# Half of the second attention's values computed as fp32 products in the opening of an eight-core decoder layer

## Chip, cores and metric

The kernel runs on all 8 cores of one Trainium2 chip. The time of a run is the device time of the slowest core, in microseconds (us). Each core computes one of the 8 batches; the cores share only the memory from which the weights come, and every core reads all of the weights.

## What is computed

One decoder layer on `x` (8 batches, 256 tokens, 1024 features), with a context `ctx` of the same shape:

```python
x = x + attn(layernorm(x))              # causal, 32 query heads, 8 key/value heads of 32, rotary positions
x = x + xattn(layernorm(x), ctx, ctx)   # Q = h@Wq+bq; K = ctx@Wk+bk; V = ctx@Wv+bv; softmax; y@Wo+bo
x = x + ffn(layernorm(x))               # activations quantised per 128-block to fp8, scaled weight matrix
```

The part that the change touches is the product `V = ctx@Wv+bv` of the second attention: 256 tokens by 1024 features times 1024 by 256. It depends on inputs alone, on nothing that the first attention computes.

## The kernel before

Everything is written by hand for one core: each engine has a straight program of its own, and semaphores join them. There is no scheduler; the order of a program is the order of its text and of a few tables of slots.

**Precision.** TensorE multiplies in the fast fp32r form, in three products: each operand is split into a high part and a low part, and `product` (L844 to L848) issues high x high, low x high and high x low. So each weight chunk (128 x 1024 numbers, 512 KB) has to land (SyncE's DMA queue, L393), to be rounded to its high part by ScalarE (`split_hi`, L503 in the profile, since that is the line of the copy helper), and to be subtracted to its low part by GpSimd (`split_lo`, L363). The chunks use a ring of 11 places, and SyncE loads a chunk into a place as soon as the chunk before it in that place has been used up (`load_up_to`).

**Chunks.** There are 48: for each attention two of K, eight of Q, two of V and eight of O, and eight of the feed-forward matrix. `CHUNK_NAMES` is the order in which TensorE uses them. Names such as `K0.1` mean matrix K of attention 0, chunk 1. A K or Q chunk gives 128 output features (8 steps over the 1024 input features, each step three products, each 256 columns wide). A V chunk holds four of the eight steps for both token tiles, so it gives 8 steps of three products.

**Opening.** SyncE issues the four pieces of `x`, then K0.0, K0.1, two rotary tables, then chunks Q0.0, V0.0, Q0.1, V0.1 and on. VectorE computes the norm of `x`; TensorE meanwhile runs 84 warm-up products (L868), transposes the normed `x` (L875) and the bias rows (L1073), runs 16 more warm-up products, waits until the transposed halves have been split (`ht_hi` by ScalarE at L516, `ht_lo` by VectorE at L661), and projects K0.0, K0.1 (`project`), then enters `timeline(0)`, whose first step is Q0.0. ScalarE's order here is: high parts of K0.0 and K0.1, four transposed halves, bias rows, high parts of chunks 2 to 5 (Q0.0, V0.0, Q0.1, V0.1, the constant `HI_FIRST` = 6), and only then the high part of the first key tile (`tile_high("K0.0")`, L525). VectorE rotates that tile in its PSUM bank (`tile_rotate`, L669 to L672), and after ScalarE's high part takes its low part (`tile_low`, L680), which frees PSUM bank 4. Q0.0 is accumulated in the same bank 4, so TensorE's first product of Q0.0 waits for this.

**Timeline.** Each attention is a software pipeline of slots; one slot is one step of three products of a Q chunk, and by offsets from a table the slot also issues score maxima, their transposes, scores, products with the probabilities and sums, copies of key tiles, value steps and output steps.

**Transition.** After attention 0's output products, TensorE projects K1.0 and K1.1 from the split context (`ct`), then all of chunk V1.0 (8 steps, into banks 6 and 7), with the transposes of the second token tile of the normed stream (`transpose_in("h", 1)`) put in before step `H1_AT` = 2 of them. Then it waits until all four halves h0 to h3 have been split, and enters `timeline(1)`: one step of Q1.0, the copied keys of K1.0 (L936, which needs banks 0 to 3: those of h2, h3, K1.0 and K1.1), three steps, the copied keys of K1.1, and so on. V1.1 is projected at slots 15, 16 and 23. At slot 25 VectorE adds the bias `bv_sb` while it copies the sums out of PSUM (L698).

**GpSimd** splits chunks 0 to 25 in order, with the context's own split among them, then adds the output bias to the residual (L484), then splits on.

## Time and profile before

| | |
|---|---|
| runs, median (lowest to highest) | 251.1 us (251.03 to 252.0), 3 runs |
| the profiled execution's own time | 251.03 us |
| its span on the slowest core (core 5) | 249.2 us; the eight cores 248.5 to 249.2 us |
| TensorE matmul, weight loads | 94%, 78% of the span |
| VectorE, ScalarE, GpSimd | 58%, 46%, 61% |
| granted TensorE clock, all cores | 0.998 to 1.000 |
| HBM read | 28.22 MB |

The span runs from the first to the last instruction of one core; the device time of the same execution is 1.8 us longer, for what lies around it. Busy shares say how full an engine is, not what it waits for; matmul records overlap, so the distance between the starts of two of them is what one costs, not the printed duration (which holds the pipeline's latency).

### The profile page before, as it was taken

The page shows a single profiled execution, that of the slowest core. Times are in us where ns is not written, and L with a number is a line of the kernel's source. Part 1 is how long each engine was busy: PE and PEld are TensorE (multiplying, and loading weights), DVE is VectorE, ACT ScalarE, POOL GpSimd, SP SyncE. Part 2 cuts the span into 40 slices and gives each one's busy share as a digit, 9 for nine tenths or more (in the row PEclk, how much of TensorE's full clock was granted, in tenths as well). Part 3 has the DMA queues.
Part 4 walks back from the last instruction along what each step waited for, and adds up shares of the span by engine and source line. Part 5 has one row for each costly group of instructions (what it writes and reads, how often), then busy time and mean ns, then how long its engine had stood idle before and what let it go on. Part 6 is the DMA issues. An engine that isn't in the chain of part 4 may idle for free.

```text
span 249.2 us, 6130 instructions; the slowest of 8 cores (248.5 to 249.2 us)
## 1 busy us (share of the span) xinstructions
PE 233.9 (94%) x2597; PEld 195.4 (78%) x2597; DVE 144.0 (58%) x291; ACT 113.5 (46%) x180; POOL 150.8 (61%) x82
## 2 busy tenths in 40 slices
PE   1979999999999989999999999999999999989994
PEld 1969988888889767678999887778876767868783
DVE  3635655568676772373734466675675237999332
ACT  2284532544766544505259536777665752010000
POOL 5099673157699733005269999888997995050500
PEclk9999999999999999999999999999999999999999
DMA  6999809851122200019960459122216020000022
GB/s 143 294 330 337 292 4 249 266 187 46 45 87 84 87 4 3 0 40 272 330 203 3 137 193 281 70 84 88 84 20 239 7 80 0 3 0 0 0 87 84
DMA packets 9119, 29.66 MB, mean 119 GB/s; under 512 B 1146, under 2 KB 1540, under 8 KB 9092
## 3 DMA queue, kind: packets, MB, share of 16 engines
q1 hardware_dynamic: 8496, 28.22, 36.4%
q10 hardware_dynamic: 596, 1.05, 1.1%
q8 instruction: 21, 0.34, 0.5%
q14 instruction: 6, 0.05, 0.1%
HBM read 28.22 MB, written 1.05 MB: 117 GB/s over the span
## 4 chain that ended last, share of the span: by engine, by line
PE 78%; DVE 11%; DMA 4%; issue 2%; ACT 2%; POOL 1%; SPq 1%; DVEq 0%
PE acc L846 14%; PE acc L847 12%; PE acc L848 12%; PE acc L1022 11%; PE heads L962 6%; PE heads L1007 6%; DMA w_raw<-in_chunks 4%; PE heads L848 3%; PE heads L846 3%; PE heads L847 3%; DVE mx L773 3%; PE heads L936 1%; PE heads L997 1%; PE acc L976 1%; PE heads L967 1%
## 5 line engine op out<-in xcount | busy, mean ns | idle before, releaser
L363 POOL TENSOR_TENSOR w_lo<-w_raw,w_hi 128x1024 fp32r<-128x1024 f32 x43 | 102.1, 2397 | 61.9 <-ACT w_hi L503 55.0
L503 ACT ACTIVATE w_hi<-w_raw 128x1024 fp32r<-128x1024 f32 x43 | 44.5, 1058 | 5.9 <-POOL w_raw L453 2.7
L846 PE MATMUL acc<-ht_hi,w_hi 128*128 128x256 f32 x144 | 43.3, 301 | 1.6 <-DVE ht_lo L661 1.6
L773 DVE TENSOR_REDUCE mx<-heads 128x4 fp32r<-128x1024 f32 (+1 forms) x32 | 33.5, 1088 | 15.7 <-PE heads L962 9.2
L847 PE MATMUL acc<-ht_hi,w_lo 128*128 128x256 f32 x144 | 40.6, 282 | 0.0
L848 PE MATMUL acc<-ht_lo,w_hi 128*128 128x256 f32 x144 | 40.6, 282 | 0.0
L846 PEld LDWEIGHTS acc<-ht_hi,w_hi 128*128 128x128 f32 x144 | 27.4, 190 | 6.1 <-issue 5.0
L847 PEld LDWEIGHTS acc<-ht_hi,w_lo 128*128 128x128 f32 x144 | 27.5, 191 | 0.2
L848 PEld LDWEIGHTS acc<-ht_lo,w_hi 128*128 128x128 f32 x144 | 27.5, 191 | 0.0
L543 ACT ACTIVATE probs_a<-heads 128x1024 f32<-128x1024 f32 (+1 forms) x16 | 13.8, 915 | 17.9 <-PE heads L1013 13.0
L543 ACT ACTIVATE probs_b<-heads 128x1024 f32<-128x1024 f32 (+1 forms) x16 | 13.8, 916 | 11.1 <-PE heads L1013 7.6
L846 PE MATMUL acc<-w_hi,on_hi 128*128 128x512 f32 x41 | 17.3, 422 | 0.3 <-DVE on_lo L792 0.3
L962 PE MATMUL heads<-keys,part 32*128 32x256 f32 (+1 forms) x384 | 15.5, 290 | 1.1 <-issue 0.8
L847 PE MATMUL acc<-w_hi,on_lo 128*128 128x512 f32 x41 | 16.1, 392 | 0.0
L848 PE MATMUL acc<-w_lo,on_hi 128*128 128x512 f32 x41 | 16.0, 391 | 0.0
L1007 PE MATMUL heads<-part,keys 32*128 32x256 f32 (+1 forms) x384 | 15.6, 283 | 0.0
L962 PEld LDWEIGHTS heads<-keys,part 32*128 32x128 f32 x384 | 12.6, 184 | 3.6 <-issue 2.9
L792 DVE TENSOR_TENSOR on_lo<-acc,on_hi 128x256 fp32r<-128x256 f32 x16 | 6.7, 422 | 14.8 <-ACT on_hi L560 14.8
L868 PE MATMUL acc<-identb 128*128 128x128 bf16 x132 | 10.2, 250 | 5.4 <-POOL ones_r L434 5.4
L1007 PEld LDWEIGHTS heads<-part,keys 32*128 32x128 f32 x384 | 13.7, 185 | 1.1
L868 PEld LDWEIGHTS acc<-identb 128*128 128x128 bf16 x132 | 9.7, 115 | 5.4 <-POOL ones_r L434 5.4
L846 PE MATMUL heads<-w_hi,on_hi 128*128 128x512 f32 x35 | 13.7, 393 | 0.0
(213 smaller groups left out, 487.0 us busy)
## 6 DMA issues: line engine op xcount, KB each, us to landing
w_raw<-in_chunks SPq DMA_DIRECT2D x43, 512.0 KB, 6.1
xres<-in_x SPq DMA_DIRECT2D x4, 256.0 KB, 4.7
c_raw_lo<-in_ctx SPq DMA_DIRECT2D x2, 512.0 KB, 8.9
out_x<-xres ACTq DMA_DIRECT2D x4, 256.0 KB, 2.4
bo_sb<-in_bo SPq DMA_DIRECT2D x1, 512.0 KB, 7.7
c_raw_hi<-in_chunks SPq DMA_DIRECT2D x1, 512.0 KB, 7.7
c_raw_lo<-in_chunks SPq DMA_DIRECT2D x1, 512.0 KB, 8.5
h_raw_hi<-in_chunks SPq DMA_DIRECT2D x1, 512.0 KB, 6.6
```

The costliest lines, as they stand in the source:

```text
L363: tensor_tensor(lo, raw_place(c), hi.bitcast(FP32), ALU.subtract).then_inc(lo_split[PLACE[c]], 1)
L503: return nc.scalar.activation(dst, src, ACT.Copy)
L543: nc.scalar.activation(probs[n % 2][:, kt, :, q0:S], by_block_of_heads[:, :, kt, q0:S], ACT.Exp, scale=SCALE).then_inc(exp_done, 1)
L773: nc.vector.reduce_max(mx[n % 2][:, qt, :].rearrange("p (g d) -> p g d", d=HD)[:, :, 0], by_block_of_heads[:, :, qt, 0:nk], AX.X).then_inc ...
L792: nc.vector.tensor_tensor(on[1][:, u, :], obank[n % 2], on[0][:, u, :].bitcast(FP32), ALU.subtract).then_inc(on_lo, 1)
L846: high = nc.tensor.matmul(dst, left[0], right[0], start=first, stop=False)
L847: nc.tensor.matmul(dst, left[1], right[0], start=False, stop=False)
L848: return high, nc.tensor.matmul(dst, left[0], right[1], start=False, stop=last)
L868: nc.tensor.matmul(acc[WARM_BANK][:, 0:P], identb[:, :], identb[:, :], start=True, stop=True)
L962: last = nc.tensor.matmul(by_block_of_heads[:, g, qt, 0:nk], q[rows, a, qt * P:(qt + 1) * P], keys[rows, u, b, 0:nk], start=i == 0 and not ...
L1007: last = nc.tensor.matmul(by_block_of_heads[:, g, kt, q0:S], left, right, start=causal and i == 0 and kt == 0, stop=(i == 3 and kt == 1) i ...
L1022: last = nc.tensor.matmul(dst[HD * g:HD * (g + 1), q0:S], left(kt), probs[n % 2][:, kt, g, q0:S], start=kt == 0, stop=kt == 1, tile_positi ...
```

## The change

- The chunk V1.0 leaves the ring. It is loaded right behind K0.0, with the first half of the context ahead of it, into `v1_raw` (memory that the first attention's output uses later). The second half of the context is loaded where both were.
- `early_values`: in the opening, after the bias rows' transpose, TensorE multiplies the raw fp32 context by the raw fp32 chunk, 4 steps for each of the two token tiles, 8 matmuls in all, into banks 6 and 7. The 16 warm-up products there are dropped. VectorE copies the two results to `v1_half` in SBUF, ahead of the rotation of K0.0.
- ScalarE splits K0.1 after the transposed halves of `x` and the bias rows, not before.
- In the transition the 8 steps of V1.0 are gone. The transposes of h2 and h3 stand before step 6 (`H1_AT`) of K1.1, and the waits for the split halves now stand in `project` at step 0 (h0, h2) and step 4 (h1, h3) of Q1.0. ScalarE and VectorE have their pieces in a matching order (h2 and h3 before K1.1's tile).
- V1.1 starts its banks anew with step 4. GpSimd adds the value bias to `v1_half` (a 128 x 512 addition) once, before the output bias, and at slot 25 VectorE adds `v1_half` in place of the bias.

```diff
-               + [f"K1.{i}" for i in range(K_CHUNKS)] + ["V1.0", "Q1.0", "Q1.1", "V1.1"]
+               + [f"K1.{i}" for i in range(K_CHUNKS)] + ["Q1.0", "Q1.1", "V1.1"]
...
+CHUNKS = len(CHUNK_NAMES)
+CHUNK_NAMES.append("V1.0")
...
-H0_AT, H1_AT = 5, 2
+H0_AT, H1_AT = 5, 6
...
-WARM_UP = {"before x": 84, "x": 16, "before y": 0, "y": 16}
+WARM_UP = {"before x": 84, "x": 0, "before y": 0, "y": 16}
...
+            load_up_to(CHUNK["K0.0"])
+            load_context(0)
+            sp.dma_start(v1_raw[:, :], chunks[CHUNK["V1.0"]]).then_inc(v1_in, 16)
             load_up_to(CHUNK["K0.1"])
...
             load_up_to(CTX_AFTER)
-            for i in range(2):
-                sp.dma_start(c_raw[1][:, i, :], ctx[:, i, :]).then_inc(ctx_in, 16)
+            load_context(1)
...
+            pool.wait_ge(v1_kept, TT)
+            nc.gpsimd.tensor_tensor(v1_half[:, :, :], v1_half[:, :, :], bv_sb[:, :].unsqueeze(1).to_broadcast([P, TT, KV]),
+                                    ALU.add).then_inc(v1_biased, 1)
...
-            for c in range(K_CHUNKS):
-                split_hi(act, scalar_copy, c)
+            split_hi(act, scalar_copy, CHUNK["K0.0"])
...
-            for c in range(K_CHUNKS, HI_FIRST):
+            for c in range(CHUNK["K0.1"], HI_FIRST):
                 split_hi(act, scalar_copy, c)
...
-                    copied = nc.vector.tensor_tensor(v_sb[:, tt, :], bank(use)[:, 0:KV], bv_sb[:, :], ALU.add)
+                    dve.wait_ge(v1_biased, 1)
+                    copied = nc.vector.tensor_tensor(v_sb[:, tt, :], bank(use)[:, 0:KV], v1_half[:, tt, :], ALU.add)
...
+            for tt in range(TT):
+                use = f"early{tt}"
+                wait_full(dve, use)
+                nc.vector.tensor_copy(v1_half[:, tt, :], bank(use)[:, 0:KV]).then_inc(v1_kept, 1)
+                dve.wait_ge(v1_kept, tt + 1)
+                dve.sem_inc(acc_out[BANK[use]], 1)
...
+                if name == "Q1.0" and k % (KT // 2) == 0:
+                    for tt in range(TT):
+                        wait_drained(pe, f"h{2 * tt + k // (KT // 2)}")
...
+            def early_values():
+
+                pe.wait_ge(ctx_in[0], 16)
+                pe.wait_ge(v1_in, 16)
+                for tt in range(TT):
+                    use = f"early{tt}"
+                    dst = take_bank(use)
+                    for k in range(KT // 2):
+                        last = nc.tensor.matmul(dst[:, 0:KV], kt_view(c_raw[1][:, 0, :], T)[:, k, tt * P:(tt + 1) * P],
+                                                kt_view(v1_raw[:, :], KV)[:, k, :], start=k == 0, stop=k == KT // 2 - 1)
                     last.then_inc(acc_full[BANK[use]], 1)
...
+            early_values()
             warm_up("x")
...
                 for k in range(KT):
+                    if i == K_CHUNKS - 1 and k == H1_AT:
+                        transpose_in("h", 1)
                     project(f"K1.{i}", k, ct)
-            for n in range(KT):
-                if n == H1_AT:
-                    transpose_in("h", 1)
-                project_values(1, n, ct)
-            for i in range(2 * TT):
-                wait_drained(pe, f"h{i}")
             timeline(1)
```

**The order on ScalarE in the opening.** From the norm to the first key tile (`w_hi0` is the high part of K0.0, `w_hi1` of K0.1, `w_hi2` to `w_hi5` of Q0.0, V0.0, Q0.1, V0.1; `part0` is the first key tile's high part). Before:

```order
L503 ACTIVATE w_hi0<-w_raw0_55 128x1024 [waits raw_in_R0]
L503 ACTIVATE w_hi1<-w_raw1_56 128x1024 [waits raw_in_R1]
L516 ACTIVATE ht_hi<-heads 128x4x128 [waits acc_full0]
...
L574 ACTIVATE bias_sb<-acc4 128x10 [waits acc_full4]
L503 ACTIVATE w_hi2<-w_raw2_57 128x1024 [waits bias_ready,raw_in_R2]
...
L503 ACTIVATE w_hi5<-w_raw5_60 128x1024 [waits raw_in_R5]
L525 ACTIVATE part0<-acc4 128x256 [waits rotated]
```

Now:

```order
L519 ACTIVATE w_hi0<-w_raw0_56 128x1024 [waits raw_in_R0]
L532 ACTIVATE ht_hi<-heads 128x4x128 [waits acc_full0]
...
L589 ACTIVATE bias_sb<-acc4 128x10 [waits acc_full4]
L519 ACTIVATE w_hi1<-w_raw1_57 128x1024 [waits bias_ready,raw_in_R1]
L519 ACTIVATE w_hi2<-w_raw2_58 128x1024 [waits raw_in_R2]
...
L519 ACTIVATE w_hi5<-w_raw5_61 128x1024 [waits raw_in_R5]
L541 ACTIVATE part0<-acc4 128x256 [waits rotated]
```

K0.1's split moved behind the bias rows; the first key tile still stands behind the split of V0.1 (`w_hi5`), the sixth chunk.

**The order on SyncE's queue in the opening**, as it is now (before, `w_raw1` stood right behind `w_raw0`, and neither `c_raw_lo` nor `v1_raw` was there):

```order
L408 DMA xres<-in_x 128x512 x4
L399 DMA w_raw0_56<-in_chunks 128x1024
L403 DMA c_raw_lo_52<-in_ctx 128x1024
L411 DMA v1_raw_53<-in_chunks 128x1024
L399 DMA w_raw1_57<-in_chunks 128x1024
L414 DMA cos_sb<-in_cos 128x256
L414 DMA sin_sb<-in_sin 128x256
L399 DMA w_raw2_58<-in_chunks 128x1024
```

Two transfers of 512 KB stand ahead of K0.1 and of all that follows.

**The order on TensorE in the transition**, from the last steps of K1.1 (`w_hi10`) to the copied keys (`part2`), as it is now:

```order
L895 MATMUL heads<-ident,xn_55 128x128 [waits acc_out0,xn_ready]
...
L895 MATMUL heads<-ident,xn_55 128x128 [waits acc_out1]
...
L866 MATMUL heads<-ct_hi,w_hi10 128x256
...
L868 MATMUL heads<-ct_lo,w_hi10 128x256
L866 MATMUL acc4<-ht_hi,w_hi0 128x256 [waits acc_out0,acc_out4,lo_split_R0]
L867 MATMUL acc4<-ht_hi,w_lo0 128x256
L868 MATMUL acc4<-ht_lo,w_hi0 128x256
L972 MATMUL heads<-part2,pick 128x512 [waits acc_out0,lo_ready,hi_ready]
L972 MATMUL heads<-part2,pick 128x512 [waits acc_out1]
```

Behind the transposes stand six products of K1.1 and then Q1.0's first, which waits for h0 and h2; before, six products of V1.0 stood ahead of the transposes and eighteen behind them.

## Rows read from the trace of the kernel before

**Rows 1.** The page, chain that ended last, share of the span by engine.

```profile
PE 78%; DVE 11%; DMA 4%; issue 2%; ACT 2%; POOL 1%; SPq 1%; DVEq 0%
```

**Rows 2.** Timeline, TensorE, opening (start us, duration us, instruction, count, [idle before]).

```profile
14.24 1.07 PE L868 MATMUL acc<-identb 128*128 128x128 bf16 x16
16.90 0.36 PE L846 MATMUL acc<-ht_hi,w_hi 128*128 128x256 f32 x1 [1.59 <-DVE ht_lo L661]
...
22.92 0.36 PE L846 MATMUL acc<-ht_hi,w_hi 128*128 128x256 f32 x1
```

**Rows 3.** Windows, core 5, opening (busy by engine; PEclk, DMA share, GB/s last).

```profile
10.00:14.00 4.00, 4.00 (x59) 3.92 (x56) 1.97 (x5) 2.58 (x4) 1.81 (x1) 1.00 1.04 345
14.00:17.00 3.00, 1.41 (x20) 1.16 (x19) 2.48 (x4) 2.87 (x7) 3.00 (x3) 1.00 0.97 328
17.00:23.00 6.00, 5.97 (x49) 5.79 (x50) 2.14 (x7) 3.19 (x4) 6.00 (x3) 1.00 1.00 334
```

**Rows 4.** Timeline, ScalarE, opening: K0.0's split, V0.1's, the first key tile.

```profile
10.20 1.06 ACT L503 ACTIVATE w_hi<-w_raw 128x1024 fp32r<-128x1024 f32 x1 [0.39 <-DMA w_raw<-in_chunks]
...
19.75 1.06 ACT L503 ACTIVATE w_hi<-w_raw 128x1024 fp32r<-128x1024 f32 x1 [0.20 <-DMA w_raw<-in_chunks]
...
21.87 0.39 ACT L525 ACTIVATE part<-acc 128x256 fp32r<-128x256 f32 x1 [1.06 <-DVE acc L672]
```

**Rows 5.** Waits, whole span: ScalarE's for landings (us in total, times, longest).

```profile
ACT w_hi L503 <- DMA w_raw<-in_chunks: 2.6, 4, 1.2
```

**Rows 6.** Timeline, VectorE, opening: low halves of `x`, K0.0's rotation begins, its low part.

```profile
14.05 2.48 DVE L661 TENSOR_TENSOR ht_lo<-heads,ht_hi 128x512 fp32r<-128x512 f32 x4 [2.01 <-ACT ht_hi L516]
20.12 0.42 DVE L669 SCALAR_TENSOR_TENSOR rope_c<-acc,sin_sb 128x256 f32<-128x256 f32 x1 [3.58 <-PE acc L848]
...
22.29 0.42 DVE L680 TENSOR_TENSOR part<-acc,part 128x256 fp32r<-128x256 f32 x1 [0.45 <-ACT part L525]
```

**Rows 7.** Timeline, TensorE, the transition.

```profile
119.79 0.28 PE L846 MATMUL heads<-ct_hi,w_hi 128*128 128x256 f32 x1
...
126.27 1.04 PE L875 MATMUL heads<-ident,xn 128*128 128x128 f32 x8
127.06 0.36 PE L846 MATMUL acc<-w_hi,ct_hi 128*128 128x256 f32 x1
...
129.29 0.28 PE L846 MATMUL acc<-ht_hi,w_hi 128*128 128x256 f32 x1
...
129.65 1.09 PE L936 MATMUL heads<-part,pick 128*128 128x512 f32 x4
```

**Rows 8.** Timelines, VectorE and ScalarE, the transition: the norm, h2 and h3.

```profile
123.54 0.82 DVE L654 TENSOR_SCALAR xn<-xres,mv,rstd 128x1024 f32<-128x1024 f32 x1
...
126.90 1.09 ACT L516 ACTIVATE ht_hi<-heads 128x512 fp32r<-128x512 f32 x2 [0.63 <-PE heads L875]
...
127.53 1.29 DVE L661 TENSOR_TENSOR ht_lo<-heads,ht_hi 128x512 fp32r<-128x512 f32 x2 [0.74 <-ACT ht_hi L516]
```

**Rows 9.** Timeline, GpSimd, after the transition: the output bias.

```profile
131.38 4.77 POOL L484 TENSOR_TENSOR xres<-xres,bo_sb 128x1024 f32<-128x1024 f32 x2
```

**Rows 10.** Timeline, TensorE, fp32 products with the probabilities, attention 1.

```profile
150.57 1.07 PE L1022 MATMUL acc<-probs_a,v_sb 128*32 128x256 f32 x16
151.46 1.05 PE L1022 MATMUL acc<-probs_a,ones 128*32 128x256 f32 x16
```

**Rows 11.** The line of the transposes: their weight loads (ns min/median/max, starts).

```profile
L875 PEld LDWEIGHTS heads<-ident,xn x40: 137/140/143, 12.2 to 237.4; 128*128 128x128 f32 x40
```

**Rows 12.** Timeline, ScalarE of core 2: V0.1's split, the first key tile.

```profile
20.55 1.06 ACT L503 ACTIVATE w_hi<-w_raw 128x1024 fp32r<-128x1024 f32 x1 [0.19 <-DMA w_raw<-in_chunks]
21.51 0.36 ACT L525 ACTIVATE part<-acc 128x256 fp32r<-128x256 f32 x1
```

**Rows 13.** The cores: spans and mean granted clock.

```profile
core 2: 248.8 us, clock 0.998
...
core 5: 249.2 us, clock 0.999
```

More of the change, by code:

```diff
@@ L58 @@
 PLACE, _ring = [], 0
-for _name in CHUNK_NAMES:
+for _name in CHUNK_NAMES[:CHUNKS]:
     if _name[0] == "F" and int(_name[2:]) in F_PLACE:
@@ L82 @@
 USE_BANK = ([(f"x{i}", i) for i in range(2 * TT)]
-            + [("rows", 4), ("K0.0", 4), ("K0.1", 5), ("V0.0", 6), ("V0.1", 7)]
+            + [("rows", 4), ("early0", 6), ("early1", 7), ("K0.0", 4), ("K0.1", 5), ("V0.0", 6), ("V0.1", 7)]
             + [(f"K0.{i} {g}", g) for i in range(K_CHUNKS) for g in range(G)]
@@ L261, in decoder_layer @@
         x_in = [sem(f"x_in{i}") for i in range(2 * TT)]
-        ctx_in = sem("ctx_in")
+        ctx_in = [sem(f"ctx_in{i}") for i in range(2)]
+        v1_in = sem("v1_in")
+        v1_kept = sem("v1_kept")
+        v1_biased = sem("v1_biased")
         raw_in = {p: sem(f"raw_in_{p}") for p in PLACES}
@@ L439, in split_context @@
             def split_context():
-                pool.wait_ge(ctx_in, 32)
+                for i in range(2):
+                    pool.wait_ge(ctx_in[i], 16)
+                    wait_full(pool, f"early{i}")
                 raw = c_raw[1][:, :, :].rearrange("p h d -> p (h d)")
@@ L818, in _ @@
             normalise(NORM["h"] + 1)
-            for i in range(K_CHUNKS):
-                tile_low(f"K1.{i}")
+            tile_low("K1.0")
             for half in range(2):
                 transposed_low("h", 1, half, ht)
+            tile_low("K1.1")
             timeline(1)
@@ L901, in project_values @@
                 w = weights(name, KV) if n % KT == 0 else [kt_view(h, KV) for h in place(CHUNK[name])]
-                dst = take_bank(use) if k == 0 else bank(use)
+                first = 0 if attn == 0 else KT // 2
+                dst = take_bank(use) if k == first else bank(use)
                 high, last = product(dst[:, 0:KV], [h[:, k, tt * P:(tt + 1) * P] for h in of_t],
-                                     [h[:, kk, :] for h in w], k == 0, k == KT - 1)
+                                     [h[:, kk, :] for h in w], k == first, k == KT - 1)
                 if n % KT == 0:
@@ L907, in project_values @@
                 if k == KT - 1:
+                    last.then_inc(acc_full[BANK[use]], 1)
+            def early_values():
[7 more added lines that the diff above has]
+                                                kt_view(v1_raw[:, :], KV)[:, k, :], start=k == 0, stop=k == KT // 2 - 1)
                     last.then_inc(acc_full[BANK[use]], 1)
```

19 lines of the change are left out of this document (10 added, 9 removed).

## The prediction

> **What bounds the kernel now.** I read the page first, for the chain of waits: TensorE carries 78% of it [rows 1]. So work taken off TensorE where it runs without a gap is time saved, and work put on it where it waits anyway is free. The change does both, so I then read two places instruction by instruction, in the timelines of the engines: the opening, and the transition between the attentions.
>
> In the opening TensorE ends its transposes at 14.2 us, runs 16 warm-up products, idles 1.59 us and starts K0.0 at 16.90, when the last low half is there [rows 2]. Q0.0 begins at 22.92. The 48 products between take 0.12 us each (5.8 us), so there is hardly a wait. The queue is full: from 10 to 23 us the DMA engines are busy without a break, at 328 to 345 GB/s [rows 3]. ScalarE's split of V0.1, the sixth chunk, starts at 19.75 on its landing; it is done at 20.81, and then ScalarE waits 1.06 us for VectorE, which rotates K0.0 [rows 4]. So the first key tile is bound by the rotation, with 1.06 us to spare on the side of the landings.
>
> In the transition TensorE runs from 119.79 to 129.65 without a gap [rows 7]: K1.0 and K1.1 (48 products), six of V1.0, 8 transposes, eighteen of V1.0, three of Q1.0, copied keys.
>
> The profiled execution took 251.03 us with a span of 249.2; the median of the runs is 251.1, 0.1 above it. What a measurement of this kernel can tell from no change is about 0.5%, here 1.26 us.
>
> **Transition: what is removed.** 24 products leave. Eighteen of them lie between 127.06 and 129.29, 0.12 us each [rows 7], so 24 are 2.9 us. Not all comes back, because V1.0 covered the splitting of h2 and h3. The transposes now stand behind 42 products: 119.79 + 42 x 0.12 = 124.8. Their input is ready at 123.54 + 0.82 = 124.36 [rows 8], so they don't wait. ScalarE's first half starts 0.63 us behind them (126.27 to 126.90), VectorE's 1.26 us (127.53), and VectorE takes 1.29 us for two [rows 7, 8]. So h2 is split 1.91 us behind the transposes, at 126.7, and h3 at 127.4. From VectorE's last low half (14.05 + 2.48 = 16.53) to the first product that needs it (16.90) are 0.37 us [rows 2, 6], so Q1.0's step 0 starts at 127.1. TensorE would be ready at 124.8 + 0.8 (transposes) + 6 x 0.12 = 126.4: a new wait of 0.7 us. Queued behind the waiting product are the copied keys, which need bank 1 (h3) and bank 3, K1.1's tile, which now stands behind h3 on both engines: ScalarE until 127.1, VectorE until 127.9. The copied keys start 0.36 us behind Q1.0's step 0 (129.29 to 129.65), at 127.5, the fourth of them 0.7 us later, at 128.2: free by a hair. Gain: 129.65 - 127.5 = **2.1 us**, with 1.1 (another microsecond of waits in this chain) and 2.9 (no wait at all) as ends.
>
> **Transition: the rest.** ScalarE loses a split of 1.06 us and GpSimd one of 2.4; both wait there anyway. GpSimd gains an addition of 128 x 512: two of 128 x 1024 take 4.77 us [rows 9], so it is 1.2 us. It stands ahead of the split of Q1.2, which started at 136.15 before; V1.1's split, ahead of it, now comes over 4 us earlier, and TensorE asks 2.1 us earlier. Price 0; without that cover it would be at most 1.2 us. VectorE's addition at slot 25 keeps its shape: 0.
>
> **Opening: the fp32 products.** The trace has fp32 matmuls of 256 columns only in tiles of 32 weight columns, four side by side. 16 records are four tiles, two steps, two records to a matmul, so four rows one behind the other; they take 151.46 - 150.57 = 0.89 us [rows 10], 0.22 a record and 0.445 a matmul. With 128 weight columns nothing runs side by side: 8 x 0.445 = 3.6 us. Upper end: a weight load of 0.14 us [rows 11] that is not hidden, 16 x 0.36 = 5.8 us. I take 3.6, because the transposes, fp32 with 128 weight columns too, take 0.79 us for eight (126.27 to 127.06), less than their loads in sequence. Are the data there? K0.0 is split at 10.20 on its landing [rows 4]; 1.05 MB more at 345 GB/s take 3.0 us, so both pieces are there at 13.2. The products run from 14.24 to 17.8, and K0.0 starts at 17.8: **+0.9 us** if nothing else were late. The warm-up products lay in the wait and give nothing back. VectorE's two copies fall between 16 and 18.5, before the rotation (20.12 + 0.9): 0. ScalarE splits K0.1 by 16.7, GpSimd has its low part at 19.1, TensorE asks at 20.7: 0.
>
> **Opening: the landings.** All that follows K0.0 lands behind 1.05 MB more, at 334 GB/s [rows 3] 3.1 us. V0.1 is then split from 22.9 to 23.95, and the first key tile is queued behind it on ScalarE, though its rotation would be over at 21.87 + 0.9 = 22.8. So the tile comes at 23.95 in place of 21.87, and its low part and Q0.0's first product follow at their old distance (21.87, 22.29, 22.92 [rows 2, 4, 6]): Q0.0 starts 2.1 us later, at 25.0. TensorE would be ready at 23.8 and waits 1.2 us. The 0.9 us of the fp32 products is inside the 2.1, not on top: the opening costs **2.1 us** on the profiled core. The Trainium skill, DMA: Bandwidth & Descriptors, section Specifications, puts the limit of one core's share of HBM at about 358 GB/s; by that figure, an estimate, the delay would be 2.9 us and the cost 1.9.
>
> Core 2 split V0.1 at 20.55 and had no slack [rows 12]: there 20.55 + 3.1 + 1.06 - 21.51 = 3.2 us. Nothing later in attention 0 gives this back, as every later wait there is counted from TensorE's own products.
>
> **Sum.** Core 5: 249.2 + 2.1 - 2.1 = 249.2. Core 2: 248.8 + 3.2 - 2.1 = 249.9 [rows 13]. The slowest core counts: 249.9 + 1.8 around the span = 251.7; as landings scatter I take 251.5. What TensorE saves in the transition is lost in the opening to the queue.
>
> **Rivals.**
> 1. *The landings don't bind.* If V0.1's split doesn't hold the first key tile, the opening costs only 0.9 us: 251.1 - 1.2 = 249.9. For it: the 1.06 us of slack. Against it: four of ScalarE's splits waited for a landing, all with the engines full [rows 5, 3]. Chance 0.17.
> 2. *The fp32 products are dear.* At 5.8 us K0.0 starts at 20.0 and Q0.0 at 26.0, 3.1 us late on every core: 251.1 + 1.0 = 252.1. It decides from 4.8 us on; below that the landings cover it. Chance 0.08.
> 3. *The clock falls; the kernel ends slower.* Before Q0.0 TensorE now idles about 1.3 us, on core 2 about 2.4. The granted clock stayed at 1.00, the 2.4 GHz level, across the idle of 1.59 us [rows 2, 3]. If it fell to 1.2 GHz, products would stand 0.24 us apart in place of 0.12; held for the 36 products of Q0.0 and V0.0's first steps, that is 4.3 us: 251.5 + 4.3 = 255.8. It decides from an idle longer than the 1.59 us seen. Chance 0.05. The Trainium skill, TensorE: Matmul & The Clock Gate, section Why this matters for your kernels, warns that long idle gaps between bursts of matmuls bring the half clock back; by that rule the kernel ends slower, and the trace's one gap here did not reach it.
> 4. *The transition gives less.* If h2 or bank 3 come 1 us later than worked out, 252.5. For it: the chain h2, h3, K1.1's tile has under 0.3 us of room. Against it: every step of it is taken from rows. Chance 0.12.
>
> **How the numbers follow.** The forecast has the remaining 0.58, and its own range is 250.5 to 252.3. With rival 1 below and 2 and 4 above, the range is 249.8 to 252.6; left out are rival 3 and the edges. Faster by over 0.5% (under 249.8) is half of rival 1 and a piece of the forecast, where the transition gives 2.9: 0.13. Slower (over 252.4) is rival 3, half of 4, part of 2, and landings later than core 2's: 0.20. Within: 0.67.
>
> **What would show it.** Right: early products from 14.3 us, 0.22 us a record, K0.0 at 17.8; V0.1's split on ScalarE at about 22.9, ended by a DMA, the first key tile right behind it, and Q0.0 at about 25.0 after over 1 us of idle; in the transition an idle of about 0.7 us ahead of Q1.0, and 7.7 us from K1.0's first product to the copied keys (before: 9.86). Wrong: Q0.0 within 1 us of 22.92, or a first key tile that waits for VectorE; records 0.3 us apart; a granted clock under 1 between 23 and 30 us.

## The result, and the profile after

The changed kernel took 266.96 us (median of 4, 266.46 to 268.39) beside 251.55 us before (4, 251.03 to 253.09): a ratio of 1.060, 95% interval 1.052 to 1.069. It is slower by 15.4 us, where 251.5 us was forecast.

**The clock.** The first view to read is the cores of the profiled execution (266.46 us): span and mean granted clock [before: rows 13].

```profile
core 0: 264.2 us, clock 0.886
...
core 2: 264.7 us, clock 0.885
...
core 4: 248.1 us, clock 1.000
core 5: 248.8 us, clock 1.000
core 6: 264.3 us, clock 0.885
core 7: 264.2 us, clock 0.886
```

Six cores ran at about 0.885 and took 264.2 to 264.7 us; cores 4 and 5 kept 1.000 and took 248.1 and 248.8, which is 0.4 to 0.5 us less than they took before (248.6 and 249.2). One program, one execution: the instructions alone did not cost 16 us. Which chip these executions ran on is not on record. Five executions are on record, and each has two pairs of cores or more at 0.883 to 0.887, always in whole pairs (0 and 1, 2 and 3, 4 and 5, 6 and 7). One of them, at 269.6 us, is not in the median.

Where the clock was lost is in the windows of core 0 (columns: stretch, length, busy time and count of TensorE's matmuls, weight loads, VectorE, ScalarE, GpSimd; then granted clock, DMA share, GB/s):

```profile
17.00:20.00 3.00, 3.00 (x23) 2.87 (x22) 0.42 (x1) 1.45 (x2) 2.33 (x2) 1.00 1.01 339
20.00:21.00 1.00, 1.00 (x10) 1.00 (x9) 0.00 (x0) 0.79 (x2) 1.00 (x1) 0.85 0.98 311
21.00:180.00 159.00, 157.69 (x1709) 135.32 (x1712) 86.01 (x179) 74.09 (x118) 93.17 (x40) 0.81 0.41 123
180.00:185.00 5.00, 5.00 (x95) 3.75 (x87) 3.45 (x5) 2.96 (x5) 4.19 (x2) 0.95 0.01 2
185.00:245.00 60.00, 58.17 (x568) 44.36 (x561) 39.95 (x81) 26.95 (x43) 38.59 (x20) 1.00 0.19 54
```

The same stretch of core 5: 1935 matmul records in place of 1709, at 1.00.

```profile
21.00:180.00 159.00, 155.02 (x1935) 131.68 (x1937) 95.88 (x195) 84.29 (x134) 106.80 (x46) 1.00 0.43 130
```

The clock fell between 20 and 21 us while TensorE was busy 3.00 of 3.00 us and 1.00 of 1.00: no idle stands before it. It fell to 0.81 of full speed, which is neither of the levels 1.2 and 2.4 GHz (0.50 and 1.00), stayed there to about 181 us, and came back. What 0.81 costs a product is in the timeline of core 0, K1.0 (start, duration, ...):

```profile
132.94 0.30 PE L866 MATMUL heads<-ct_hi,w_hi 128*128 128x256 f32 x1
...
136.14 0.30 PE L866 MATMUL heads<-ct_hi,w_hi 128*128 128x256 f32 x1
```

The second is the 24th product behind the first: 0.1333 us each, beside 0.120 on core 5 (42 products from 121.58 to 126.61 below). So 161 us at 0.81 hold what takes 161 x 0.120 / 0.1333 = 145 us at 1.00. The loss is 16 us by this ruler (an estimate, as other forms of product stretch otherwise), and that is also the difference of the spans in this execution, some 264.4 beside 248.5. It is not 19% of 161, because the distance of two products does not follow the clock all the way: at 0.50 it is 0.213 us (run e2 below), which would make 0.107 at 1.00, and it is 0.12.

**The steps of the prediction, on the undisturbed core.** TensorE of core 5, opening [before: rows 2] and transition [before: rows 7]:

```profile
14.62 0.23 PE L1109 MATMUL acc<-ident,bias_rows 10*128 10x10 f32 x1
14.77 3.72 PE L942 MATMUL acc<-v_raw,c_raw_lo 128*128 128x256 f32 x16
18.14 0.47 PE L866 MATMUL acc<-ht_hi,w_hi 128*128 128x256 f32 x1
...
24.70 0.36 PE L866 MATMUL acc<-ht_hi,w_hi 128*128 128x256 f32 x1 [0.46 <-DVEq L701]
...
121.58 0.28 PE L866 MATMUL heads<-ct_hi,w_hi 128*128 128x256 f32 x1
...
126.61 1.04 PE L895 MATMUL heads<-ident,xn 128*128 128x128 f32 x8
...
128.83 0.35 PE L866 MATMUL acc<-ht_hi,w_hi 128*128 128x256 f32 x1 [0.47 <-DVE ht_lo L675]
...
129.25 1.08 PE L972 MATMUL heads<-part,pick 128*128 128x512 f32 x4
```

Sixteen records of the early values take 18.14 - 14.77 = 3.37 us, 0.21 each. Q0.0 starts at 24.70 (22.92 before). From K1.0 to the copied keys are 129.25 - 121.58 = 7.67 us (9.86 before). ScalarE of core 5 [before: rows 4]: V0.1's split waits for its landing, and the first key tile follows it.

```profile
22.71 1.06 ACT L519 ACTIVATE w_hi<-w_raw 128x1024 fp32r<-128x1024 f32 x1 [0.56 <-DMA w_raw<-in_chunks]
23.68 0.36 ACT L541 ACTIVATE part<-acc 128x256 fp32r<-128x256 f32 x1
```

Opening +1.78 and transition -2.19 make -0.4, and that is what the core gained. One sign came out smaller than forecast: ahead of Q0.0 TensorE idled 0.46 us, not over 1 us.

### The profile page after: what moved, and what is told of

It is laid out like the page before. It is cut to its first block, busy times and chain, and to the rows that moved or that the text cites. A ratio compares the mean times of both kernels' runs of the same rounds, so it can differ in the third digit from the quotient of the medians.

```text
span 264.7 us, 6089 instructions; the slowest of 8 cores (248.1 to 264.7 us)
## 1 busy us (share of the span) xinstructions
PE 251.2 (95%) x2573; PEld 209.8 (79%) x2573; DVE 144.7 (55%) x293; ACT 113.2 (43%) x179; POOL 149.1 (56%) x82
## 4 chain that ended last, share of the span: by engine, by line
PE 79%; DVE 8%; DMA 5%; SPq 3%; ACT 2%; POOL 1%; issue 1%; DVEq 0%
PE acc L866 14%; PE acc L868 12%; PE acc L867 12%; PE acc L1058 11%; PE heads L1043 6%; PE heads L998 6%; DMA w_raw<-in_chunks 5%; PE heads L868 3%; PE heads L867 3%; PE heads L866 3%; PE heads L972 2%; PE acc L1012 1%; PE heads L1033 1%; DVE mx L787 1%; SPq L399 1%; PE heads L1003 1%
## 5 line engine op out<-in xcount | busy, mean ns | idle before, releaser
L369 POOL TENSOR_TENSOR w_lo<-w_raw,w_hi 128x1024 fp32r<-128x1024 f32 x42 | 99.2, 2380 | 79.0 <-ACT w_hi L519 71.9
L866 PE MATMUL acc<-ht_hi,w_hi 128*128 128x256 f32 x144 | 46.1, 320 | 1.3 <-DVEq L701 1.0
L868 PE MATMUL acc<-ht_lo,w_hi 128*128 128x256 f32 x144 | 43.2, 300 | 0.0
L867 PE MATMUL acc<-ht_hi,w_lo 128*128 128x256 f32 x144 | 43.2, 300 | 0.0
L866 PEld LDWEIGHTS acc<-ht_hi,w_hi 128*128 128x128 f32 x144 | 30.7, 213 | 6.3 <-issue 5.1
L867 PEld LDWEIGHTS acc<-ht_hi,w_lo 128*128 128x128 f32 x144 | 31.0, 215 | 0.2
L868 PEld LDWEIGHTS acc<-ht_lo,w_hi 128*128 128x128 f32 x144 | 30.9, 215 | 0.0
L998 PE MATMUL heads<-keys,part 32*128 32x256 f32 (+1 forms) x384 | 17.2, 314 | 0.3 <-issue 0.3
L868 PE MATMUL heads<-w_lo,on_hi 128*128 128x512 f32 x35 | 14.3, 410 | 0.0
L867 PE MATMUL heads<-w_hi,on_lo 128*128 128x512 f32 x35 | 14.3, 409 | 0.0
```

The lines of the kernel that those rows point to most:

```text
L369: tensor_tensor(lo, raw_place(c), hi.bitcast(FP32), ALU.subtract).then_inc(lo_split[PLACE[c]], 1)
L866: high = nc.tensor.matmul(dst, left[0], right[0], start=first, stop=False)
L867: nc.tensor.matmul(dst, left[1], right[0], start=False, stop=False)
L868: return high, nc.tensor.matmul(dst, left[0], right[1], start=False, stop=last)
L998: last = nc.tensor.matmul(by_block_of_heads[:, g, qt, 0:nk], q[rows, a, qt * P:(qt + 1) * P], keys[rows, u, b, 0:nk], start=i == 0 and not ...
```

## The experiments

There are two main theories for the fall. **The burst** (theory A in the expectations below): eight fp32 products with real data, one behind the other, bring the clock down. **The idle**: the wait ahead of Q0.0, or the missing warm-up products, do. The expectations also weigh a theory B (some other part of the change does it) and a theory C (any opening in which TensorE has no idle does it). Lines of code in the diffs are TensorE's program unless said otherwise. Runs e1 to e8 were on one chip (14), where the kernel before took 251.2 us; each ratio is to the kernel before. The changed kernel itself was not run on chip 14, so e2, e3 and e4 are held against it through e1, which has its burst and its fall there.

### e1: the kernel before, with the burst alone

```diff
-            warm_up("x")
+            for tt in range(TT):
+                for k in range(KT // 2):
+                    nc.tensor.matmul(acc[6 + tt][:, 0:KV], xn[:, tt, k * P:(k + 1) * P], xres[:, tt, 0:KV],
+                                     start=k == 0, stop=k == KT // 2 - 1)
```

> The kernel before, with its 16 warm-up products of the opening replaced by 8 fp32 products (128 weight columns, 256 wide, normed x times x, results unused); no transfer, no split and nothing of the transition is touched. Theory A (the burst of 3.4 us of dense fp32 products is what brings the granted clock down to 0.81): the clock falls at about 20 us on most cores and stays there for some 160 us, so the time is 251.1 + 0.9 + about 16 = 266 to 269 us. Theory B (the clock falls because of something else in the change: two more transfers, TensorE without its idle in the transition): the clock stays at 1.00 and the time is 251.1 + 0.9 = 252.0 us (K0.0 begins 0.9 us later). Theory C (any opening of TensorE without its idle of 1.6 us brings it down): as A, and then e2 is at full clock too, since it keeps the idle; a later run separates A and C.

268.96 us (2), ratio 1.071 (1.069 to 1.073); all eight cores at 0.884 to 0.888. Windows of core 0:

```profile
17.00:20.00 3.00, 3.00 (x21) 2.82 (x20) 0.00 (x0) 2.48 (x3) 3.00 (x3) 1.00 1.01 324
20.00:21.00 1.00, 1.00 (x10) 1.00 (x9) 0.00 (x0) 0.47 (x1) 1.00 (x1) 0.96 1.03 344
21.00:180.00 159.00, 157.98 (x1705) 136.08 (x1707) 84.43 (x175) 70.67 (x113) 89.92 (x38) 0.81 0.41 121
180.00:185.00 5.00, 4.86 (x83) 3.89 (x83) 3.05 (x7) 4.10 (x5) 3.19 (x3) 0.97 0.31 105
```

Here no chunk is moved and no product leaves the transition. The fall is the changed kernel's, to the window. The 16 executions of the kernel before that ran beside it kept 0.997 or above. On this chip the burst is enough.

### e2: the changed kernel without its burst

```diff
-                    for k in range(KT // 2):
-                        last = nc.tensor.matmul(dst[:, 0:KV], kt_view(c_raw[1][:, 0, :], T)[:, k, tt * P:(tt + 1) * P],
-                                                kt_view(v1_raw[:, :], KV)[:, k, :], start=k == 0, stop=k == KT // 2 - 1)
+                    for k in range(KT):
+                        last = nc.tensor.matmul(dst[:, (k % 2) * P:(k % 2 + 1) * P], identb[:, :], identb[:, :],
+                                                start=True, stop=True)
```

> The changed kernel, with the 8 fp32 products replaced by 16 bf16 warm-up products into the same banks (so half of the second attention's values is left out); transfers, splits and transition are as in the changed kernel. Theory A: granted clock 1.00 on all cores. The time is then the sum of my prediction without the clock: the cores 4 and 5, which kept their clock in the changed kernel, lost 0.4 us of span (248.6 to 248.1, 249.2 to 248.8); here 250.6 us, 250.0 to 251.5. Theory B: clock 0.81, 266 us.

Half of the second attention's values is left out here: 16 small bf16 products stand in the burst's place. 252.37 us (7), ratio 1.004 (1.001 to 1.007), where 250.6 was expected; no window at 0.81. In the profiled execution core 3 took 250.8 us at a mean of 0.993, the others 247.9 to 249.1; in six of the seven executions one core or more was at 0.992 or 0.993. Its TensorE, timeline and windows:

```profile
25.09 0.35 PE L866 MATMUL acc<-ht_hi,w_hi 128*128 128x256 f32 x1 [2.82 <-DVEq L701]
...
26.99 0.41 PE L866 MATMUL acc<-ht_hi,w_hi 128*128 128x256 f32 x1
...
28.70 0.41 PE L868 MATMUL acc<-ht_lo,w_hi 128*128 128x256 f32 x1
```

```profile
22.00:25.00 3.00, 0.28 (x3) 0.07 (x1) 0.42 (x1) 1.99 (x3) 3.00 (x3) 1.00 1.02 333
...
26.00:29.00 3.00, 3.00 (x17) 3.00 (x16) 1.22 (x3) 1.33 (x2) 3.00 (x2) 0.51 0.97 339
29.00:30.00 1.00, 1.00 (x5) 0.82 (x5) 0.00 (x0) 0.42 (x1) 1.00 (x2) 0.76 1.12 377
```

Eight products take 28.70 - 26.99 = 1.71 us, 0.213 each. This is the prediction's rival 3, really there: with the burst gone, TensorE idles up to 2.8 us before Q0.0, and on one core the clock then went to the 1.2 GHz level for 3.5 us. It costs 2.5 us on that core, not 16, and recovers. So the two falls are two things, and the idle is not the cause of the long one.

### e3: the changed kernel with zeros as the moving operand

```diff
-                                                kt_view(v1_raw[:, :], KV)[:, k, :], start=k == 0, stop=k == KT // 2 - 1)
+                                                mx[0][:, :, :].rearrange("p a b -> p (a b)").bitcast(FP32), start=k == 0, stop=k == KT // 2 - 1)
```

> The changed kernel, with the moving operand of the 8 fp32 products taken from a tile of zeros (half of the second attention's values is left out); same instructions, same times of each. If the clock answers to the current that the products draw, zeros draw less and it stays at 1.00: 250.6 us. If it answers to the products being issued at all, it falls to 0.81 as in the changed kernel: 266 us.

Here too half of the second attention's values is left out. 250.92 us (8), ratio 1.001 (0.998 to 1.003). Its burst on core 0 (timeline) is 3.72 us long like the changed kernel's; behind it (windows) the clock is 1.00.

```profile
13.50 3.72 PE L942 MATMUL acc<-mx,c_raw_lo 128*128 128x256 f32 x16
```

```profile
20.00:21.00 1.00, 1.00 (x10) 1.00 (x10) 0.76 (x2) 0.70 (x2) 1.00 (x1) 1.00 1.01 385
21.00:180.00 159.00, 154.34 (x1940) 130.88 (x1941) 95.39 (x193) 84.77 (x134) 106.53 (x46) 1.00 0.42 129
```

Same instructions, same loads, same waits, other data: no fall on the chip on which e1's burst fell in both executions. So neither the moved chunks nor the order of instructions is enough; the data of the burst decide. The Trainium skill, TensorE: Matmul & The Clock Gate, section Seeing it yourself, describes such a third state: a peak-current limiter takes the clock to 13/16 (0.8125) once three cores of a die run dense matmuls, depends on the data, and all-zero operands don't trip it. The level (0.81) and the data dependence agree. Two of its statements don't fit these rows: there the whole die falls, while here cores 4 and 5 kept 1.00 beside 6 and 7 at 0.885; and by it the kernel before, TensorE busy 94% of the time on eight cores with real data, would run at 13/16, by an estimate from that page 251.1 x 0.1333 / 0.12 = some 279 us, while it ran at 0.998 to 1.000. The measurement decides.

### e4: all the work, the fp32 products spread

In the changed kernel one early product stands behind every second step of K0.0 and K0.1, and nothing in the wait before them:

```diff
-            early_values()
...
                 for k in range(KT):
                     project(f"K0.{i}", k, ht)
+                    if k % 2:
+                        early_value(4 * i + k // 2)
```

> The changed kernel's whole work, with the 8 fp32 products spread: one behind every second step of K0.0 and K0.1 (so each 0.43 us of fp32 stands between pieces of 0.72 us of fp32r), and VectorE's two copies behind the key tiles. Theory A in the form that the unbroken burst matters: clock 1.00. K0.0 then starts at 16.9 again and K0.1 ends 3.4 us later than there, at 26.1, so Q0.0 starts about 2.6 to 3.3 us later than before (25.5 to 26.2), and with 2.2 us back in the transition the time is 251.1 + 0.8 = 251.9 us, 251.2 to 252.6. In the form that the sum of work in the opening matters: clock 0.81 and 267 us.

253.65 us (4), ratio 1.010 (1.009 to 1.012). No 0.81 anywhere. What it costs is the idle that the burst had filled: on core 5 TensorE stands still from the bias rows (14.70) to K0.0, and then

```profile
14.70 0.23 PE L1112 MATMUL acc<-ident,bias_rows 10*128 10x10 f32 x1
16.97 0.36 PE L866 MATMUL acc<-ht_hi,w_hi 128*128 128x256 f32 x1 [2.04 <-DVE ht_lo L675]
```

```profile
18.00:21.00 3.00, 3.00 (x13) 2.73 (x12) 0.00 (x0) 1.75 (x2) 1.91 (x2) 0.51 1.03 332
21.00:22.00 1.00, 1.00 (x8) 0.97 (x6) 0.00 (x0) 0.80 (x2) 1.00 (x1) 0.76 1.01 320
```

the 1.2 GHz level for 3.5 us on six of eight cores (251.3 to 251.8 us; the two that kept 1.00: 249.3 and 249.6). That is why the time is over the expected 251.2 to 252.6. So the same work can be had without the long fall, in four executions of four. That it is the unbroken burst that counts is the likely reading; e4 also brings an idle ahead of K0.0 that the changed kernel does not have, though in each execution two or three cores kept 1.00 throughout.

### e5 and e6: half the burst, and a burst of fp32r

e5 is e1 with `for tt in range(1)`: four products. e6 puts 24 fp32r products, high x high, in the same place:

```diff
-            warm_up("x")
+            pe.wait_ge(hi_split["R0"], 1)
+            for k in range(24):
+                nc.tensor.matmul(acc[6][:, 0:KV], whi[0][:, k % 8 * P:(k % 8 + 1) * P], whi[0][:, 0:KV], start=k == 0, stop=k == 23)
```

> As e1, with 4 fp32 products in place of 8 (1.7 us, in TensorE's wait, so nothing is late). If the clock answers to any fp32 burst there: 0.81 from about 21 us, 267 us. If the length of the burst counts, as e4 (singles between fp32r, no fall) makes likely: clock 1.00 and 251.1 us. I expect the second, with 0.7.

> The kernel before, with the 16 warm-up products replaced by 24 fp32r products (128 weight columns, 256 wide, 2.9 us without a gap; a weight chunk times itself, unused). It makes TensorE as dense as the fp32 burst did, in the form of products that the rest of the kernel uses. Theory A (fp32 products draw more than fp32r ones): clock 1.00, 251.1 + about 0.3 us. Theory C (what brings the clock down is that the opening has no idle): clock 0.81, 267 us.

e5: 251.24 us (8), ratio 1.000 (0.997 to 1.002). Seven of eight executions kept 1.00; in one, at 267.3 us, cores 4 and 5 ran at 0.885. So four products bring the same fall at times. e6: 251.93 us (8), ratio 1.003 (1.002 to 1.004), no fall; its burst on core 0 is 3.0 us long (K0.0 starts at 17.13), e1's 3.4:

```profile
14.16 3.13 PE L1077 MATMUL acc<-w_hi 128*128 128x256 f32 x24
```

So it is not enough that TensorE is dense in the opening (theory C). What is left is the form of the product or its data: products of fp32 take two records of 0.21 us where fp32r takes one of 0.12, but e6 multiplies weights by weights and e1 activations by activations, and these two are not kept apart here. For the form speaks the kernel before, which multiplies activations by weights in fp32r from 17 to 23 us at 1.00 [rows 3].

### e7: the burst at another time

```diff
+            for k in range(KT):
+                nc.tensor.matmul(acc[5][:, 0:KV], xn[:, k // 4, k % 4 * P:(k % 4 + 1) * P], xn[:, 0, HALF:HALF + KV],
+                                 start=k == 0, stop=k == KT - 1)
             for i in range(2 * TT):
                 wait_drained(pe, f"h{i}")
```

> The kernel before, with 8 fp32 products (normed h times normed h, unused) in one burst of 3.5 us in the transition, behind V1.0 and ahead of Q1.0; the opening untouched. If such a burst brings the clock down wherever it stands, it falls to 0.81 some us behind 129 and stays for 160 us or to the end: about 120 us of span are left, of which some 100 are TensorE's, so 251.1 + 3.5 + 12 to 15 = 267 to 270 us. If only the opening is sensitive (the start of all cores together, weight transfers at full rate): 251.1 + 3.5 = 254.6 us.

254.64 us (2), ratio 1.014 (1.010 to 1.017), clock 1.00: 3.4 us, the burst's own length, and no fall (timeline and windows of core 0).

```profile
128.48 3.62 PE L1092 MATMUL acc<-xn 128*128 128x256 f32 x16
131.75 0.47 PE L846 MATMUL acc<-ht_hi,w_hi 128*128 128x256 f32 x1
```

```profile
21.00:180.00 159.00, 156.11 (x1918) 132.87 (x1920) 92.63 (x187) 80.85 (x129) 102.76 (x44) 1.00 0.39 128
```

Eight such products that cost 17.8 us at 14.9 us cost 3.4 at 128.5. Their data are not the same as e1's (the moving operand is normed), and there are two executions of each, so place and data are not quite apart.

### e8: the landings, by themselves

e3, and on ScalarE the first key tile ahead of the splits of Q0.1 and V0.1:

```diff
-            for c in range(CHUNK["K0.1"], HI_FIRST):
+            for c in range(CHUNK["K0.1"], HI_FIRST - 2):
                 split_hi(act, scalar_copy, c)
-            for i in range(K_CHUNKS):
-                tile_high(f"K0.{i}")
+            tile_high("K0.0")
+            for c in range(HI_FIRST - 2, HI_FIRST):
+                split_hi(act, scalar_copy, c)
+            tile_high("K0.1")
```

> As e3 (the changed kernel with zeros as moving operand, so that the clock stays), with one change on ScalarE: the first key tile's high part stands ahead of the splits of Q0.1 and V0.1. It tests the term of the landings: if the first key tile waited for V0.1's landing, Q0.0 now starts about 0.9 us later than in the kernel before and not 1.8 to 2.1, and the time is 0.9 to 1.2 us under e3's 250.9: 249.9 us. If the landings didn't bind, 250.9 as e3.

250.22 us (9), ratio 0.996 (0.995 to 0.997), 0.7 us under e3 where 0.9 to 1.2 was expected. On core 5 ScalarE's first key tile now waits for VectorE's rotation, and Q0.0 starts at 23.27 in place of e3's 24.01. ScalarE and TensorE of e8, then TensorE of e3:

```profile
22.22 0.39 ACT L541 ACTIVATE part<-acc 128x256 fp32r<-128x256 f32 x1 [1.20 <-DVE acc L688]
22.50 2.00 ACT L519 ACTIVATE w_hi<-w_raw 128x1024 fp32r<-128x1024 f32 x2
```

```profile
23.27 0.36 PE L868 MATMUL acc<-ht_hi,w_hi 128*128 128x256 f32 x1
```

```profile
24.01 0.36 PE L866 MATMUL acc<-ht_hi,w_hi 128*128 128x256 f32 x1 [0.48 <-DVEq L701]
```

So it is shown that the landings held the first key tile, as the prediction had it, and what undoing that brings. One of the nine executions took 276.8 us, with cores 0 and 1 at a mean of 0.821 and cores 2 and 3 at 0.92; one of 84 executions of the kernel before in these experiments was like it (273.0 us, cores 6 and 7 at 0.855). So a rare fall comes without any real burst, and single runs prove little; the changed kernel's came in each of the five executions above.

### e9 to e12: why the opening, on a second chip

Three kernels asked whether a full DMA queue is what the opening has and 129 us lacks. e9 puts e7's burst ahead of K1.0 (about 120 us, the queue full), e10 puts e1's burst behind K0.1, e12 is e1 with the loads from Q0.0 on held until the burst is over. e11 is a version meant to win: the changed kernel, with its burst cut in two (one token tile in the opening's wait, the other behind K0.1) and e8's order on ScalarE; VectorE copies the early values behind the key tiles:

```diff
-            early_values()
+            early_values([0])
             warm_up("x")
...
                 for k in range(KT):
                     project(f"K0.{i}", k, ht)
+            early_values([1])
```

The edit of e12 (SyncE, then TensorE behind the burst):

```diff
+            sp.wait_ge(held_loads, 1)
             load_up_to(CTX_AFTER)
...
+            last.then_inc(held_loads, 1)
```

> The kernel before, with 8 fp32 products (normed h times itself, unused) in one burst ahead of K1.0, at about 120 us, where the DMA engines load at 250 to 290 GB/s; in e7 the burst stood at 129 to 133 us, and nothing was loaded from 130 on. If it is burst and loading together that bring the clock down: 0.81 from some us later for some 160 us or to the end, about 267 us. If only the opening is sensitive: clock 1.00 and 251.1 + 3.5 = 254.6 us.

> The kernel before, with the burst of 8 fp32 products (normed x times x) behind K0.1 and ahead of Q0.0, at 22.7 to 26.2 us, and without the 16 warm-up products gone: those stay. Loading is at its full rate there. If loading decides, or the first 30 us or so: clock 0.81 and 267 to 270 us. If only the very first stretch does (the burst right behind warm-up and transposes): clock 1.00 and 251.1 + 3.5 - 0.2 = 254.4 us.

> All of the changed kernel's work, with the early values in two bursts of four (1.7 us each): the first token tile's in TensorE's wait in the opening, the second's behind K0.1; ScalarE takes the first key tile ahead of the splits of Q0.1 and V0.1; VectorE copies the two results behind the key tiles. By e5 four products leave the clock at 1.00 in most executions. The opening then costs 1.5 us (Q0.0 at 22.7 + 1.73), the transition gives 2.2: 250.4 us, 249.9 to 251.0. If the sum of fp32 work in the first 25 us decides and not the burst: 267 us.

> As e1 (the kernel before with the burst of 8 fp32 products in the opening), but SyncE issues the loads from Q0.0 on only when the burst has ended, so nothing is loaded during it. If loading at full rate is part of what brings the clock down: clock 1.00, and the time is longer by the late landings (V0.1 lands about 26 us in place of 19.7, Q0.0 starts about 5 us later): 256 us. If the burst is enough by itself: clock 0.81 and 270 to 274 us.

They came to a chip (4) on which the kernel before itself took 253.05 us, at mean clocks of 0.976 to 1.000, with a core under 0.99 in each of its 13 executions: e9 257.24 us (2), ratio 1.016 (1.010 to 1.023); e10 256.82 (2), 1.015 (1.010 to 1.020); e11 252.63 (10), 0.998 (0.996 to 1.000); e12 262.82 (2), 1.038 (1.031 to 1.045). Core 0 of e10, windows, and of e12:

```profile
23.00:35.00 12.00, 12.00 (x74) 11.14 (x73) 5.57 (x15) 3.93 (x8) 6.38 (x3) 0.84 0.59 204
35.00:120.00 85.00, 83.15 (x1126) 68.91 (x1126) 50.34 (x111) 39.45 (x67) 44.41 (x18) 1.00 0.30 92
```

```profile
14.00:20.00 6.00, 6.00 (x38) 5.57 (x38) 1.88 (x4) 0.90 (x3) 3.12 (x2) 1.00 0.19 59
20.00:25.00 5.00, 3.59 (x30) 3.39 (x29) 1.64 (x5) 2.65 (x3) 2.62 (x2) 0.95 1.02 331
25.00:30.00 5.00, 1.90 (x9) 1.93 (x10) 2.06 (x6) 1.99 (x4) 5.00 (x3) 0.61 0.99 266
```

On this chip 0.81 comes for 6 to 15 us (cores 0 and 5 of these runs) and goes again, here behind a burst, and in e10, e11 and e12 at 125 to 140 us too, where none of them has one. A fall of 12 us costs by the spacing of the products 12 x (1 - 0.120 / 0.1333) = 1.2 us, not 16. e12's time is mostly late chunks: TensorE was busy 1.90 of 5 us and fell to the half clock. It tells nothing on the long fall, and neither do e9 and e10, as nothing in this set fell for long. The changed kernel itself and e1 were not run on this chip. e11 is 2.2 us over its expected 250.4, on a chip on which the kernel before too takes 1.9 us more than on chip 14.

### f1 to f4: the same again, on a third chip

f1 is the changed kernel unaltered, f2 is e10, f3 is e9, f4 is e11.

> The changed kernel itself, as the measure of this chip. On a chip like that of the first eight experiments: clock 0.81 from 20 to about 183 us on most cores, 266 to 268 us against 251. On a chip like that of the last four: 0.81 for 10 to 20 us, and 253 to 255 us, as before on that chip or up to 1.5 us more.

> e10 again (the kernel before with a burst of 8 fp32 products at 23 to 26 us). If the opening is sensitive as a whole, or loading decides: as long a stretch at 0.81 as f1 has (267 to 271 us on a chip where f1 has 266). If only the first stretch is: clock 1.00, 254.6 us.

> e9 again (the kernel before with the burst of 8 at 120 us, beside loading at 250 to 290 GB/s; the same burst at 129 us without loading, e7, left the clock at 1.00 and cost 3.5 us). If burst and loading together decide: 0.81 from about 123 us, as long as in f1 or to the end. If the place decides: clock as in the kernel before, and 3.5 us more.

> e11 again (all the changed kernel's work, the early values in two bursts of four, and the first key tile ahead of the splits of Q0.1 and V0.1). On the other chip it was 252.6 against 253.1 us. On a chip where f1 has 266: 250.4 us if two bursts of four keep the clock; 267 if the sum of fp32 work in the first 25 us decides.

On chip 7 (before: 251.3 us) the changed kernel took **251.79 us** (8, 250.97 to 253.06), ratio 1.002 (0.999 to 1.005), clock 0.993 to 1.000 on every core of every execution. In the two slowest of the eight (252.70 and 253.06) one core each stood at 0.993 and took 250.9 and 251.3 us, as core 3 of e2 did; no trace of these two is kept. f2: 254.3 (7), 1.011 (1.009 to 1.014); f3: 255.09 (2), 1.014 (1.006 to 1.021), clock 1.00. Core 0 of f1, windows:

```profile
20.00:21.00 1.00, 1.00 (x10) 1.00 (x9) 0.00 (x0) 0.72 (x1) 1.00 (x1) 1.00 0.98 324
21.00:180.00 159.00, 154.43 (x1924) 131.11 (x1922) 95.70 (x194) 84.29 (x135) 106.48 (x46) 1.00 0.44 131
```

The burst did not bring this chip's clock down to 0.81 in eight executions, so f2 and f3 can't say either what makes the opening special. f4: 250.36 us (10), ratio 0.994 (0.991 to 0.997). Its TensorE on core 0: four products in the wait ahead of K0.0, four ahead of Q0.0, no idle before Q0.0 (23.73).

```profile
14.24 1.99 PE L944 MATMUL acc<-v_raw,c_raw_lo 128*128 128x256 f32 x8
...
22.19 1.89 PE L944 MATMUL acc<-v_raw,c_raw_lo 128*128 128x256 f32 x8
23.73 0.47 PE L868 MATMUL acc<-ht_hi,w_hi 128*128 128x256 f32 x1
```

### g1 and g2: changed kernel and split burst, side by side on a fourth chip

> The changed kernel once more, as the measure of the chip: 251 to 252 us with clock 1.00, or 266 to 268 us with 0.81 from 20 us on, or 253 to 255 us with short stretches at 0.81.

> All the changed kernel's work with the early values in two bursts of four and the first key tile ahead of two splits. Where g1 keeps its clock: 250.4 us, 0.994 of the kernel before. Where g1 falls to 0.81 for long: 250.4 us if the length of one burst decides (e5: four products alone left it in seven executions of eight), 267 us if the sum of fp32 work in the opening decides.

On chip 10 (before: 251.36 us, all eight executions at 0.992 or above) the changed kernel took 266.52, 251.08 and 266.49 us: in the first cores 4 to 7 ran at 0.886, in the third cores 0, 1 and 4 to 7, in the second none. No ratio is given for three executions of two kinds. g2 took 250.41 us (5, 250.21 to 250.59), ratio 0.995 (0.992 to 0.998), every core at 0.998 or above. So the changed kernel is one of two: as fast as before, or 15 us slower, by chip and by execution. The split burst did not fall in any of 15 executions on chips 7 and 10, and is 0.5 to 0.6% faster than the kernel before there. Ten of the 15 were on chip 7, where the changed kernel did not fall either, and five without a fall beside two falls in three are few: that the split avoids the fall is likely, and not shown. On chip 4 its core 0 had 0.82 from 21 to 35 us and 0.94 from 120 to 140, and was level with the kernel before (0.998). On chip 14, where e1 fell both times, it was not run.

## Why the prediction failed

**The step that failed** is in "Opening: the fp32 products", and in the sum that took it over: the products were priced by duration alone (8 x 0.445 = 3.6 us), and every product behind them at the full clock of the trace before [rows 3]. The trace of before had fp32 products only in tiles of 32 weight columns [rows 10] and transposes, and no burst of eight with real data and 128 weight columns; that they could lower the clock for all that follows was put at nothing without a reason. They did: 161 us at 0.81, 16 us. That the burst does it by itself is shown by e1, and that its data matter by e3. The list of what would show the forecast wrong named "a granted clock under 1 between 23 and 30 us", and that is the row that did.

**Rival 3** (the clock falls, slower, chance 0.05, 255.8 us) had the direction and not the mechanism: it needed an idle ahead of Q0.0, and on core 0 the fall came at 20 to 21 us inside unbroken work. The idle fall exists (e2, e4: the 1.2 GHz level for 3.5 us), but it costs 2 to 2.5 us. The Trainium skill, TensorE: Matmul & The Clock Gate, section Why this matters for your kernels, has both rules, the idle gap and the 13/16 clock for all-core matmuls; the prediction weighed the first only. The kernel before spoke against the second, at 1.00 with eight cores busy. What was missed is that a clock of 1.00 in the kernel before says nothing for a form of product that the kernel before does not have.

**The terms that held**, on cores at full clock:

- *fp32 products, 3.6 us*: 3.37 from first product to K0.0 (0.21 a record, not 0.22). K0.0 at 18.14 against 17.8; its products began 0.5 us later than assumed, because the transposes did. Rival 2 (records of 0.36) falls.
- *Landings*: V0.1's split at 22.7 against 22.9, on a DMA, the key tile right behind it; Q0.0 at 24.70 against 25.0. The cost is 1.8 us where 2.1 was said, and e8 shows its cause. Rival 1 falls. The idle ahead of Q0.0 was to be 25.0 - 23.8 = 1.2 us and is 24.70 - 24.08 = 0.6 (0.46 in the row), as the landing came a little earlier and K0.0 a little later.
- *Transition*: 7.67 us from K1.0 to the copied keys against 7.7; the new idle ahead of Q1.0 is 128.83 - 128.08 - 0.12 = 0.6 us against 0.7. The gain is 2.2 against 2.1. Rival 4 falls.
- *Sum*: 251.79 us on the chip without falls and 250.92 with zeros on chip 14, against 251.5; that is +0.5 and -0.2 us to the kernel before there, against +0.4. It is near partly by luck, for the forecast took its slowest core from core 2 (Q0.0 3.2 us later, span 249.9). In f1 core 2 has Q0.0 at 24.19, 1.7 us later than its 22.54 in the trace of before, and a span of 248.3; cores 3 and 7, at 25.75 and 25.71, took the 249.8.

**What stays open.** That the cause is current is stated by the Trainium skill, TensorE: Matmul & The Clock Gate, section Seeing it yourself, and fits e3; no run here measured a current. Whether the form fp32 or the data made the difference between e1 and e6 is open too. Why eight products at 15 us brought chip 14's clock down for 160 us and eight at 129 us did not (e7) is not settled: the chips that came for e9, e10, e12, f2 and f3 did not show the long fall. Nor is why the clock comes back at 181 us, why pairs of cores fall together, or why chips 7 and 10 differ.

## What to carry to other kernels

When a change brings in a new form of matmul on all cores, its duration is only its first price: read the granted clock of every core before any other row, and bound what a lower clock would cost over the rest of the kernel: here 16 us beside terms of 2. A kernel that keeps 1.00 is no proof for a new form. Short groups of fp32 products with fp32r products between them had no long fall in e4 (four executions) and in 15 of the split burst; time such a change on more than one chip. Where a burst had covered an idle of TensorE, look at what is left when it goes: behind such an idle the half clock came in e2 and e4. Whether warm-up products put there would hold it off was not tried.

## What the hardware showed that was not expected

- Granted clock has a level of 0.81 besides 0.50 and 1.00. On chip 14 eight fp32 products of 256 columns with 128 weight columns (3.4 us at 15 us) brought it on in two executions of two; the same with a zero moving operand (e3, eight executions), 24 of fp32r (3.0 us, eight executions), and four products in seven of eight executions did not.
- It outlasts its cause: 161 us behind a burst of 3.4 us on chip 14. The changed kernel's burst brought it on in none of eight executions on chip 7 and in two of three on chip 10. On chip 4 it came for 6 to 15 us, behind a burst and without one.
- In the long falls cores went in pairs, 0 and 1, 2 and 3, 4 and 5, 6 and 7, the two of a pair within 0.003 of each other, and not by die: 4 and 5 alone (e5), all but 4 and 5 (the profiled execution).
- At 0.81 an fp32r product of 256 columns takes 0.133 us, at 1.00 0.120, at 0.50 0.213.
- An idle does not decide by its length alone: in e4 TensorE stood still 2.27 us on core 5 (14.70 to 16.97), which then fell to 0.50, and 2.28 us on core 0 (14.12 to 16.40), which did not; in e2 core 3 fell behind 2.82 us, and core 6 kept 1.00 behind 2.72.
